# A three-stage front end on one core: adding similarities to their transposes on TensorE, and normalising three of four batches on GpSimd

## The chip, the cores and the metric

The kernel runs on one core of one Trainium2 chip. The metric is the time of one execution on the device, in microseconds (us). In the text PE is TensorE, DVE is VectorE, ACT is ScalarE, POOL is GpSimd and SP is SyncE, whose queue issues most DMAs; PEld is the loading of TensorE's stationary operand.

## The reference, cut to what matters

Four residual blocks follow one another on x of shape (4, 256, 256). The change lies in the first block and in the layer norm that leads into the second:

```python
def layernorm(x): return (x - mean(x)) / sqrt(var(x) + 1e-5)      # over the last axis

# block 1, h = ctx_512 (4, 256, 64), adjacency = layernorm(x)
sim    = h @ Wq.T @ Wk @ h.T / 16                # (4, 256, 256)
keep   = sim >= (76th largest value of its row)
A      = sigmoid(sim) * keep
A      = (A + A.swapaxes(-1, -2)) * 0.5
g      = sigmoid(gamma_raw)
x      = x + (1 - g) * layernorm(x) + g * A

# block 2: the row's best expert of 8, from sigmoid(layernorm(x) @ router_w)
x      = x + route_max * expert(layernorm(x))
# blocks 3 and 4: 16-head attention against ctx_512, then a quantised feed-forward net
```

## The kernel before

All engines have a program of their own, written out by hand; an engine does its instructions in the order written, and waits on counting semaphores where it needs another. Nothing is reordered by a scheduler. The 4 batches of 256 rows make 8 tiles of 128 rows, two to a batch; t is a tile, b a batch.

The front stage, up to about 95 us, runs these in parallel:

- DVE finds each row's 76th largest similarity in `top_k(b)`: 10 rounds of an instruction that takes the 8 largest (L655), with 9 of one that strikes them out (L662), both tiles in turn. It ends with the masked sigmoid `adj` (L676), which raises `adj_ok`. Inside `top_k(b)`, after the round r = 5, stands `new_x(b - 1)`, and after r = 8 `normalize(b - 1)`, both for the batch before; those of the last batch stand behind the loop.
- `new_x(b)` waits for the transposes of `adj` in PSUM (`adjT_ps`), adds `adj` to them into `asum` (two L687), adds half of g times that to x (two L690) and takes mean and variance of the new rows (L636, L637, `stat1_ok`). `normalize(b)` (two L700) waits for the inverse deviation from POOL (`rstd_ok`), writes `ln_sb`, and raises `ln_ok`.
- POOL computes in `base(b)` x + (1 - g) layernorm(x) (L355 to L368), one batch ahead, and in `inv_std` (L355, L356) the inverse deviation.
- PE does products of weights for the later attention (L986 to L1022, spread over the four batches by `HEADS_OF` and `PAIRS_OF`; ACT copies each result out). Between them stand `router(b - 1)` (L1036, transposes of `ln_sb`; L1041, the logits) and `adjacency_T(b)` (L1054, four transposes of `adj`). The order is: weights of batch 0, `adjacency_T(0)`, weights, `router(0)`, `adjacency_T(1)`, weights, `router(1)`, `adjacency_T(2)`, weights, `adjacency_T(3)`, `router(2)`, `router(3)`.
- SP loads the experts' weights: gate once L986 has been copied out (L269), up once L1022 has (L272, `m_ok`), the halves of down after `adj_ok` of all tiles and after the last logits (L276).

Behind the last logits (L1041) come the choice of expert on DVE, a scatter of the 8 tiles to DRAM by POOL (L380), the reading back of sorted rows, the 12 expert slots, then blocks 3 and 4, none of which the change touches.

The wait and the sums in question:

```python
                    if b and r == 5:
                        new_x(b - 1)
                    if b and r == 8:
                        normalize(b - 1)
```

Of the kernel before, what the change touches and what calls it, by code (L numbers as in the profile page):

```python
# [18 lines left out]
P = 128  # L19
B, N, D = 4, 256, 256  # L20
# [26 lines left out]
def program(nc, x, ctx, w0q, w0k, gamma, router, gate_w, up_w, down_w, w1q, kcq, kckv, wqr, wkr, wo,  # L47
            fg, fu, fd, rope_q, rope_k, out, moe_in, moe_out):
    es = ExitStack()
    with es:  # L50
# [3 lines left out]
        def sem(name):  # L54
# [3 lines left out]
        big = sb("big", [P, 3 * 8192])  # L58
# [12 lines left out]
        sig = big[:, 18432:20480].rearrange("p (t m) -> p t m", t=T)  # L71
        adj = big[:, 20480:22528].rearrange("p (t m) -> p t m", t=T)
        left = big[:, 22528:23040].rearrange("p (b m) -> p b m", b=2)
        asum = big[:, 23040:23552].rearrange("p (b m) -> p b m", b=2)
        ctx_sb = big[:, 23552:24064].rearrange("p (t d) -> p t d", t=T)
        rT = big[:, 24064:24576].rearrange("p (c n) -> p c n", c=C)

# [13 lines left out]
        x_sb = sb("x_sb", [P, T, D])  # L91
        ln_sb = sb("ln_sb", [P, T, D])
# [15 lines left out]
        ident = sb("ident", [P, P])  # L108
# [8 lines left out]
        mv = sb("mv", [P, T, 2])  # L117
        rstd = sb("rstd", [P, T])
        veps = sb("veps", [P, T])
        neghalf = sb("neghalf", [P, T])  # L120
        gam = sb("gam", [P, 4])
# [64 lines left out]
        ps = [psum[:, i, :] for i in range(8)]  # L186
# [3 lines left out]
        names = """x_in0 x_in1 ctx_in w0_in gam_in router_in rope_k_in wkr_in w1q_in kcq_in wo_in kckv_in  # L190
            gate_in up_in down_in zero_out ident_ok masks_ok kvr_ok ctxT_ps ctxT_ok g_ps g_ok uT_ps uT_ok
            sim_ps sim_ok sig_ok kvrT_ps kvrT_ok a_ps a_ok wkr_zero wrT_ps wrT_ok fold_ps fold_ok woT_ps woT_ok m_ps m_ok
            gam_ok adj_ok adjT_ps stat_ok base_ok x1_ok stat1_ok rstd_ok ln_ok
            lnT_ps lnT_ok logit_ps route_ok onehot_ok rank_ps pos_ok slot_ok scat_out
            xs_in0 xs_in1 xs_in2 xsT_ps xsT_ok gate_ps up_ps silu_ok hid_ok hidT_ps hidT_ok y_ps ys_ok wst_ok ys_out0 ys_out1
            yg_in0 yg_in1 yg_in2 yg_in3 yg_in4 yg_in5 yg_in6 yg_in7 rope_q_in stat2_ok rstd2_ok ln2_ok ln2T_ps ln2T_ok
# [6 lines left out]
        S = {n: sem(n) for n in names}  # L203

        def link(eng, name, count, ins):

            count[0] += 1
            ins.then_inc(S[name], 1)
            eng.wait_ge(S[name], count[0])
# [8 lines left out]
        def adjT_bank(b):  # L218
            return 7 if b == B - 1 else 2
# [96 lines left out]
        def _(pool):  # L316
            n = [0]
# [35 lines left out]
            def inv_std(t, k=1):  # L353

                link(pool, "pool_step", n, pool.tensor_scalar(veps[:, t:t + k], mv[:, t:t + k, 1], LN_EPS, None, ALU.add))  # L355
                return pool.tensor_tensor(rstd[:, t:t + k], veps[:, t:t + k], neghalf[:, t:t + k], ALU.pow)  # L356
# [14 lines left out]
            for b in range(B):  # L371
                if b + 1 < B:
                    base(b + 1)
                pool.wait_ge(S["stat1_ok"], 2 * b + 2)
                inv_std(2 * b, 2).then_inc(S["rstd_ok"], 1)

            pool.wait_ge(S["zero_out"], 16)
            pool.wait_ge(S["pos_ok"], 1)
# [253 lines left out]
        def _(dve):  # L632
            n = [0]
# [10 lines left out]
            def top_k(b):  # L644

                dve.wait_ge(S["sim_ok"], 2 * b + 2)
                if b:
                    dve.wait_ge(S["adj_ok"], 2 * b)
                at = [None, None]
                for r in range(ROUNDS):  # L650
                    for i in range(2):
                        if at[i]:
                            dve.wait_ge(S["dve_step"], at[i])
                        src = sim[:, 2 * b + i, :] if r == 0 else left[:, i, :]
                        dve.max(out=m8[:, i, :], in_=src).then_inc(S["dve_step"], 1)  # L655
                        n[0] += 1
                        at[i] = n[0]
                    if r < ROUNDS - 1:
                        for i in range(2):
                            dve.wait_ge(S["dve_step"], at[i])  # L660
                            src = sim[:, 2 * b + i, :] if r == 0 else left[:, i, :]
                            dve.match_replace(out=left[:, i, :], in_to_replace=m8[:, i, :], in_values=src,  # L662
                                              imm_value=LOWEST).then_inc(S["dve_step"], 1)
                            n[0] += 1
                            at[i] = n[0]

                    if b and r == 5:
                        new_x(b - 1)
                    if b and r == 8:
                        normalize(b - 1)  # L670
                dve.wait_ge(S["sig_ok"], b + 1)
                for i in range(2):
                    dve.wait_ge(S["dve_step"], at[i])
                    t = 2 * b + i
                    kth = (TOPK - 1) % 8
                    dve.scalar_tensor_tensor(out=adj[:, t, :], in0=sim[:, t, :], scalar=m8[:, i, kth:kth + 1],  # L676
                                             in1=sig[:, t, :], op0=ALU.is_ge, op1=ALU.mult).then_inc(S["adj_ok"], 1)

            def new_x(b):

                dve.wait_ge(S["adjT_ps"], b + 1)
                dve.wait_ge(S["base_ok"], 2 * b + 2)
                dve.wait_ge(S["gam_ok"], 2)
                dve.wait_ge(S["adj_ok"], 2 * b + 2)
                for i in range(2):
                    t = 2 * b + i
                    link(dve, "dve_step", n, dve.tensor_tensor(asum[:, i, :], ps[adjT_bank(b)][:, i * N:(i + 1) * N], adj[:, t, :], ALU.add))  # L687
                for i in range(2):
                    t = 2 * b + i
                    dve.scalar_tensor_tensor(out=x_sb[:, t, :], in0=asum[:, i, :], scalar=gam[:, 3:4],  # L690
                                             in1=x_sb[:, t, :], op0=ALU.mult, op1=ALU.add).then_inc(S["x1_ok"], 1)
                for i in range(2):
                    t = 2 * b + i
                    dve.wait_ge(S["x1_ok"], t + 1)
                    moments(t, "stat1_ok")

            def normalize(b):
                dve.wait_ge(S["rstd_ok"], b + 1)
                for t in (2 * b, 2 * b + 1):
                    dve.tensor_scalar(ln_sb[:, t, :], x_sb[:, t, :], mv[:, t, 0:1], rstd[:, t:t + 1],  # L700
                                      ALU.subtract, ALU.mult).then_inc(S["ln_ok"], 1)
# [13 lines left out]
            def over_t(a):  # L715
# [19 lines left out]
                out=place[:, :, :], in0=over_t(offs[:, :]), scalar=float(BR),  # L735
# [215 lines left out]
        def _(pe):  # L951
# [6 lines left out]
            for b in range(B):  # L958
                for i in range(HALVES):
                    mm = pe.transpose(ps[CTXT_BANK[b]][0:DC, i * P:(i + 1) * P], ctx_sb[:, 2 * b + i, :], ident[:, :])  # L960
                mm.then_inc(S["ctxT_ps"], 1)
            pe.wait_ge(S["g_ok"], 1)
            for b in range(B):
# [5 lines left out]
                for t in (2 * b, 2 * b + 1):  # L969
                    if t >= 3:  # L970
                        pe.wait_ge(S["sim_ok"], t - 2)
                    pe.matmul(ps[5 + t % 3][:, 0:N], uT[:, t * P:(t + 1) * P], ctxT[:, b * N:(b + 1) * N],
                              start=True, stop=True).then_inc(S["sim_ps"], 1)
            pe.wait_ge(S["kvr_ok"], B)
            for t in range(T):
                mm = pe.transpose(ps[t // 4][0:DC, (t % 4) * P:(t % 4 + 1) * P], kvr[:, t, :], ident[:, :])
# [68 lines left out]
            def adjacency_T(b):  # L1045

                pe.wait_ge(S["adj_ok"], 2 * b + 2)
                if b == B - 1:
                    pe.wait_ge(S["m_ok"], PAIRS)
                elif b:  # L1050
                    pe.wait_ge(S["route_ok"], b)
                for i in range(2):
                    for j in range(2):
                        mm = pe.transpose(ps[adjT_bank(b)][:, i * N + j * P:i * N + (j + 1) * P],  # L1054
                                          adj[:, 2 * b + j, i * P:(i + 1) * P], ident[:, :])
                mm.then_inc(S["adjT_ps"], 1)

            pe.wait_ge(S["sim_ok"], T)
            for b in range(B):
# [351 lines left out]
```

## Time and profile before

| | us |
|---|---|
| median of 3 runs | 503.4 (501.82 to 503.95) |
| the profiled execution, its own time | 503.0 |
| its span, first to last instruction | 501.5 |
| PE busy in the span | 416.5 (83%) |
| DVE busy | 343.8 (69%) |
| ACT busy | 248.9 (50%) |
| POOL busy | 152.6 (30%) |

All times of the trace are counted from the start of the span. Busy shares are averages over stages with different limits: the chain that ended last is 67% PE and 20% DVE over the whole span, but nearly all DVE up to about 81 us. Where a group of instructions is shown merged ("x4"), the first number is its start and the second the time from the first's start to the last's end; instructions of PE overlap, so the distance between two starts is shorter than the duration of one.

### The profile page before, as it was taken

To read this page: it belongs to the slowest core of one execution; us is meant where nothing else is said; L and a number is where in the kernel's file an instruction comes from. 1 tells how busy PE (TensorE), PEld (TensorE's weight loads), DVE (VectorE), ACT (ScalarE), POOL (GpSimd) and SP (SyncE) were. 2 spreads that over 40 slices of the span, in tenths; PEclk is the share of its full clock that TensorE was granted. 3 is DMA by queue.
4 is the path that set the end of the run, shared out by engine and by line. 5 is a ranking of instruction groups with operands and counts; after the bars stand their busy time and mean duration, and the time that the engine had idled before them with its cause. 6 is when DMAs were issued, how large, how long until landed. Compare 5 with 4: busy or idle time off the path is not lost.

```text
span 501.5 us, 7796 instructions
## 1 busy us (share of the span) xinstructions
PE 416.5 (83%) x2562; PEld 282.7 (56%) x2566; DVE 343.8 (69%) x854; ACT 248.9 (50%) x653; POOL 152.6 (30%) x246
## 2 busy tenths in 40 slices
PE   5878833219999991679999999999999999889974
PEld 2476623103444440556777777777777776666742
DVE  3999997314444433657777888888888885658774
ACT  3456710102222321016756666666666666657883
POOL 6956421230000005445333334444433331101100
PEclk9999975559999996789999999999999999999996
DMA  6973669740111103700000000000000000000001
GB/s 207 310 204 133 247 216 357 231 143 12 43 45 51 33 23 94 252 0 2 0 1 2 0 2 1 1 1 1 2 1 1 1 1 1 2 0 1 23 25 38
DMA packets 33478, 33.95 MB, mean 68 GB/s; under 512 B 10656, under 2 KB 28320, under 8 KB 33184
## 3 DMA queue, kind: packets, MB, share of 16 engines
q1 hardware_dynamic: 32672, 31.37, 19.7%
q0 software_dynamic: 768, 2.10, 1.2%
q8 instruction: 21, 0.34, 0.3%
q14 instruction: 17, 0.14, 0.1%
HBM read 28.22 MB, written 5.24 MB: 67 GB/s over the span
## 4 chain that ended last, share of the span: by engine, by line
PE 67%; DVE 20%; DMA 4%; issue 3%; ACT 3%; POOL 2%; SPq 0%; DVEq 0%; ACTq 0%; POOLq 0%
PE psum L1186 16%; PE psum L1122 13%; PE psum L1209 7%; PE psum L1198 6%; PE psum L1231 6%; DVE big L662 6%; PE psum L1219 5%; PE psum L1257 5%; DVE m L655 5%; PE psum L1327 2%; DMA big<-moe_out,pos 2%; PE psum L1144 1%; POOL moe_in L380 1%; PE psum L1336 1%; DVE stats L636 1%
## 5 line engine op out<-in xcount | busy, mean ns | idle before, releaser
L1186 PE MATMUL psum<-lnT,a_all 128*128 128x256 f32 x384 | 96.0, 402 | 5.8 <-DVE big L834 5.1
L1186 PEld LDWEIGHTS psum<-lnT,a_all 128*128 128x128 f32 x384 | 73.4, 198 | 27.2 <-issue 14.9
L834 DVE TENSOR_TENSOR big<-psum,rope_sb 128x768 f32<-128x768 f32 x64 | 58.2, 951 | 40.3 <-PE psum L1186 34.6
L399 POOL TENSOR_TENSOR big<-big 64x512 f32<-64x512 f32 x32 | 40.5, 1264 | 121.2 <-DVE big L834 121.1
L539 ACT ACTIVATE ln_sb<-psum,nmax 128x256 f32<-128x256 f32 x128 | 60.1, 481 | 16.5 <-DVE nmax L842 16.5
L851 DVE TENSOR_SCALAR ln_sb<-ln_sb,rsum 128x256 f32<-128x256 f32 x128 | 63.0, 551 | 1.1
L551 ACT COPY big<-psum 128x512 f32<-128x512 f32 x64 | 34.4, 589 | 43.4 <-PE psum L1219 43.4
L842 DVE TENSOR_REDUCE nmax<-psum 128x2 f32<-128x512 f32 x64 | 41.2, 685 | 5.8 <-PE psum L1209 5.5
L1122 PE MATMUL psum<-big,lnT 128*64 x96 | 44.9, 612 | 0.0
L400 POOL TENSOR_TENSOR big<-big 64x512 f32<-64x512 f32 x32 | 40.6, 1269 | 1.9
L1209 PE MATMUL psum<-kvrT,big 64*128 64x256 f32 x256 | 36.3, 402 | 0.5 <-ACT big L530 0.5
L760 DVE COPY wst<-big 128x512 f32 x36 | 13.7, 423 | 31.4 <-PE psum L1124 18.4
L1198 PE MATMUL psum<-big,fold 128*64 128x256 f32 x256 | 34.7, 392 | 0.0
L1231 PE MATMUL psum<-big,kvr 128*64 128x256 f32 x256 | 33.2, 380 | 1.5 <-ACT big L551 1.5
L355 POOL TENSOR_SCALAR veps<-mv 128x1 f32<-128x1 f32 (+1 forms) x24 | 5.4, 226 | 94.9 <-DVE mv L637 87.5
L387 POOL DMA_INDIRECT big<-moe_out,pos x8 | 7.9, 986 | 86.5 <-DMA moe_out<-bufB 84.6
L1219 PE MATMUL psum<-ident,ln_sb 128*128 128x128 f32 x256 | 33.3, 273 | 0.5 <-DVE ln_sb L851 0.5
L1219 PEld LDWEIGHTS psum<-ident,ln_sb 128*128 128x128 f32 x256 | 29.7, 141 | 4.3 <-DVE ln_sb L851 1.1
L1257 PE MATMUL psum<-m_all,big 128*128 128x256 f32 x128 | 30.4, 384 | 0.8 <-DVE big L933 0.8
L655 DVE MAX8 m<-big 128x8 f32<-128x256 f32 x80 | 29.7, 412 | 0.3
L662 DVE MATCH_REPLACE8 big<-m,big 128x256 f32<-128x256 f32 x72 | 28.9, 409 | 0.0
L539 ACT ACTIVATION_READ_ACCUMULATOR ln_sb<-psum,nmax 128x1 f32 x128 | 26.8, 209 | 0.0
(191 smaller groups left out, 781.5 us busy)
## 6 DMA issues: line engine op xcount, KB each, us to landing
big<-in_L_ffn_gate_w_dram SPq DMA_DIRECT2D x1, 4096.0 KB, 14.8
big<-in_L_ffn_up_w_dram SPq DMA_DIRECT2D x1, 4096.0 KB, 14.3
big<-in_L_ffn_down_w_dram SPq DMA_DIRECT2D x2, 2048.0 KB, 8.5
big<-in_L_xattn_Wq_dram SPq DMA_DIRECT2D x1, 2048.0 KB, 13.2
big<-in_L_xattn_Wo_dram SPq DMA_DIRECT2D x1, 2048.0 KB, 10.3
big<-in_L_xattn_w_kc_q_dram SPq DMA_DIRECT2D x1, 1536.0 KB, 17.9
moe_in<-zero SPq DMA_DIRECT2D x1, 1536.0 KB, 6.7
ln_sb<-moe_in SPq DMA_DIRECT2D x12, 128.0 KB, 2.2
```

The source lines that it names most:

```text
L539: act.activation(probs[:, n2, 2 * g + i, :], ps[4 + g][:, i * N:(i + 1) * N], ACT.Exp, bias=nmax[:, n2, 2 * g + i:2 * g + i + 1], accum_ou ...
L655: dve.max(out=m8[:, i, :], in_=src).then_inc(S["dve_step"], 1)
L662: dve.match_replace(out=left[:, i, :], in_to_replace=m8[:, i, :], in_values=src, imm_value=LOWEST).then_inc(S["dve_step"], 1)
L834: ins = dve.tensor_tensor(prod[:, s % 2, at, :], q, rope_sb[:, k], ALU.mult)
L851: ins = dve.tensor_scalar(probs[:, n2, g, :], probs[:, n2, g, :], rsum[:, n2, g:g + 1], None, ALU.mult)
L1122: pe.matmul(out[lo], tokens[:, c * P:c * P + BR], w[:, bass.ds(e, 1), c, :].rearrange("p a i -> p (a i)"), start=first, stop=last)
L1186: mm = pe.matmul(ps[j // 2][:, (j % 2) * N:(j % 2 + 1) * N], a_all[:, p, c, at:at + P], lnT[:, c, b * N:(b + 1) * N], start=(c == 0), stop ...
L1198: mm = pe.matmul(ps[2][g * R:(g + 1) * R, 0:N], fold[:, p, j, g * R:(g + 1) * R], prod[:, n2, units[g], :], start=(j == 0), stop=(j == 1))
L1209: mm = pe.matmul(ps[4 + g][:, i * N:(i + 1) * N], qrT[rows, n2, i * P:(i + 1) * P], kvrT[rows, b * N:(b + 1) * N], start=True, stop=True)
L1219: mm = pe.transpose(ps[6 + k][:, g * P:(g + 1) * P], probs[:, s % 2, g, k * P:(k + 1) * P], ident[:, :])
L1231: mm = pe.matmul(ps[3][g * DC:(g + 1) * DC, 0:N], kvr[:, 2 * b + k, :], probsT[:, k, 2 * g:2 * g + 2, :].rearrange("p g n -> p (g n)"), st ...
L1257: mm = pe.matmul(ps[o_bank(t)][:, 0:D], ctxT_all[:, a, t * P:(t + 1) * P], m_all[:, a, :], start=(a == 0), stop=(a == PAIRS - 1))
```

## The change

`asum` and the two additions on DVE are gone. On PE `adjacency_T(b)` becomes, for each tile, a matrix product of the identity with the tile of `adj` (256 columns), which opens the sum in PSUM, and two products of a block of `adj` with the identity (128 columns each), which add the transposed blocks to it. They are plain fp32 products; before, the four were in TensorE's transposing mode. DVE's L690 reads the sum from PSUM. For batches 0 to 2, the two normalising instructions move from DVE (after r = 8 of the next `top_k`) to POOL, right behind `inv_std`; the last batch's stay on DVE. POOL and DVE both raise `ln_ok`.

```diff
@@ gpsimd
                 pool.wait_ge(S["stat1_ok"], 2 * b + 2)
-                inv_std(2 * b, 2).then_inc(S["rstd_ok"], 1)
+                ins = inv_std(2 * b, 2)
+                if b == B - 1:
+                    ins.then_inc(S["rstd_ok"], 1)
+                else:
+                    link(pool, "pool_step", n, ins)
+                    for t in (2 * b, 2 * b + 1):
+                        pool.tensor_scalar(ln_sb[:, t, :], x_sb[:, t, :], mv[:, t, 0:1], rstd[:, t:t + 1],
+                                           ALU.subtract, ALU.mult).then_inc(S["ln_ok"], 1)
@@ vector
                     if b and r == 5:
                         new_x(b - 1)
-                    if b and r == 8:
-                        normalize(b - 1)
...
-                dve.wait_ge(S["adjT_ps"], b + 1)
+                dve.wait_ge(S["asum_ps"], b + 1)
                 dve.wait_ge(S["base_ok"], 2 * b + 2)
                 dve.wait_ge(S["gam_ok"], 2)
-                dve.wait_ge(S["adj_ok"], 2 * b + 2)
                 for i in range(2):
                     t = 2 * b + i
-                    link(dve, "dve_step", n, dve.tensor_tensor(asum[:, i, :], ps[adjT_bank(b)][:, i * N:(i + 1) * N], adj[:, t, :], ALU.add))
-                for i in range(2):
-                    t = 2 * b + i
-                    dve.scalar_tensor_tensor(out=x_sb[:, t, :], in0=asum[:, i, :], scalar=gam[:, 3:4],
+                    dve.scalar_tensor_tensor(out=x_sb[:, t, :], in0=ps[adjT_bank(b)][:, i * N:(i + 1) * N], scalar=gam[:, 3:4],
                                              in1=x_sb[:, t, :], op0=ALU.mult, op1=ALU.add).then_inc(S["x1_ok"], 1)
...
             def normalize(b):
-                dve.wait_ge(S["rstd_ok"], b + 1)
+                dve.wait_ge(S["rstd_ok"], 1)
@@ tensor
                 for i in range(2):
+                    pe.matmul(ps[adjT_bank(b)][:, i * N:(i + 1) * N], ident[:, :], adj[:, 2 * b + i, :], start=True, stop=False,
+                              skip_group_check=True)
                     for j in range(2):
-                        mm = pe.transpose(ps[adjT_bank(b)][:, i * N + j * P:i * N + (j + 1) * P],
-                                          adj[:, 2 * b + j, i * P:(i + 1) * P], ident[:, :])
-                mm.then_inc(S["adjT_ps"], 1)
+                        mm = pe.matmul(ps[adjT_bank(b)][:, i * N + j * P:i * N + (j + 1) * P],
+                                       adj[:, 2 * b + j, i * P:(i + 1) * P], ident[:, :], start=False, stop=(j == 1),
+                                       skip_group_check=True)
+                mm.then_inc(S["asum_ps"], 1)
```

PE at the last batch, where `adjacency_T(3)` stands between the last weight products (L1022) and `router(2)` (L1036, L1041); L1053 and L1056 are the new lines, `big` holds `adj`:

```order
 L1022 MATMUL psum<-big 64x256 x4
-L1054 MATMUL psum<-ident,big 128x128 x4
+L1053 MATMUL psum<-big,ident 128x256
+L1056 MATMUL psum<-ident,big 128x128 x2
+L1053 MATMUL psum<-big,ident 128x256
+L1056 MATMUL psum<-ident,big 128x128 x2
 L1036 MATMUL psum<-ident,ln_sb 128x128 x4
 L1041 MATMUL psum<-router_sb,big 128x8 x4
```

Four instructions become six; the same happens in the other three batches.

DVE in `top_k(1)`, from round 5 to the masked sigmoid, before:

```order
L687 TENSOR_TENSOR big<-psum,big 128x256 [waits gam_ok,adj_ok,base_ok,adjT_ps]
L687 TENSOR_TENSOR big<-psum,big 128x256 [waits dve_step]
L690 SCALAR_TENSOR_TENSOR x_sb<-big,gam,x_sb 128x256 [waits dve_step]
L690 SCALAR_TENSOR_TENSOR x_sb<-big,gam,x_sb 128x256
...
L662 MATCH_REPLACE big<-m,big 128x256 [waits dve_step] x2
L700 TENSOR_SCALAR ln_sb<-x_sb,mv,rstd 128x256 [waits rstd_ok]
L700 TENSOR_SCALAR ln_sb<-x_sb,mv,rstd 128x256
L655 MAX m<-big 128x8 [waits dve_step] x2
```

and with the change (its L661, L668 and L680 are the lines L655, L662 and L676 of before):

```order
L690 SCALAR_TENSOR_TENSOR x_sb<-psum,gam,x_sb 128x256 [waits gam_ok,base_ok,asum_ps]
L690 SCALAR_TENSOR_TENSOR x_sb<-psum,gam,x_sb 128x256
...
L668 MATCH_REPLACE big<-m,big 128x256 [waits dve_step] x2
L661 MAX m<-big 128x8 [waits dve_step] x2
L680 SCALAR_TENSOR_TENSOR big<-big,m 128x256 [waits dve_step,sig_ok]
```

Four instructions have left DVE in each of the three later `top_k`; the wait on PE stands at the same place.

POOL after the statistics of batch 0's new rows, with the change (L380 is the new line; before, L356 of this group was followed directly by the next tile's L355):

```order
L354 TENSOR_SCALAR veps<-mv 128x2 [waits stat1_ok]
L355 TENSOR_TENSOR rstd<-veps,neghalf 128x2 [waits pool_step]
L380 TENSOR_SCALAR ln_sb<-x_sb,mv,rstd 128x256 [waits pool_step]
L380 TENSOR_SCALAR ln_sb<-x_sb,mv,rstd 128x256
L354 TENSOR_SCALAR veps<-mv 128x1 [waits stat_ok]
```

Two instructions of 128x256 stand ahead of `base(2)`, and likewise ahead of `base(3)`; batch 2's stand ahead of the last `inv_std`.

## Rows read from the trace of the kernel before

**Rows 1.** The chain that ended last, in order of time: start, duration, what.
```profile
42.00 1.06 DVE ln_sb L700 x2
...
60.43 1.06 DVE ln_sb L700 x2
...
78.85 0.64 DVE ln_sb L700 x2
...
83.07 0.88 DVE x_sb L690 x2
...
88.77 1.89 PE psum L1041 x8
...
107.60 2.15 DMA ln_sb<-moe_in
...
111.81 1.05 PE psum L1122
...
446.12 3.45 PE psum L1257 x16
```

**Rows 2.** Timeline of DVE: start, duration, line, operation, operands, idle before.
```profile
34.83 0.88 DVE L687 TENSOR_TENSOR big<-psum,big 128x256 f32<-128x256 f32 x2
35.74 0.88 DVE L690 SCALAR_TENSOR_TENSOR x_sb<-big,gam,x_sb 128x256 f32<-128x256 f32 x2
...
71.69 0.87 DVE L687 TENSOR_TENSOR big<-psum,big 128x256 f32<-128x256 f32 x2
...
80.08 0.86 DVE L676 SCALAR_TENSOR_TENSOR big<-big,m 128x256 f32<-128x256 f32 x2
82.15 0.88 DVE L687 TENSOR_TENSOR big<-psum,big 128x256 f32<-128x256 f32 x2 [1.21 <-PE psum L1054]
```

**Rows 3.** Timeline of PE, same columns, 34 to 84 us.
```profile
34.18 0.60 PE L1054 MATMUL psum<-ident,big 128*128 128x128 f32 x4
...
41.30 0.71 PE L1004 MATMUL psum<-bufA 128*128 128x128 f32 x4
...
47.62 0.63 PE L1054 MATMUL psum<-ident,big 128*128 128x128 f32 x4 [0.36 <-ACT route L448]
...
61.55 0.66 PE L1036 MATMUL psum<-ident,ln_sb 128*128 128x128 f32 x4 [0.22 <-DVE ln_sb L700]
...
64.30 0.63 PE L1054 MATMUL psum<-ident,big 128*128 128x128 f32 x4 [0.36 <-ACT route L448]
...
67.68 0.65 PE L1022 MATMUL psum<-big 128*64 128x256 f32 x4 [0.56 <-ACT m_all L476]
81.00 1.12 PE L1054 MATMUL psum<-ident,big 128*128 128x128 f32 x4 [12.66 <-DVE big L676]
81.91 1.06 PE L1036 MATMUL psum<-ident,ln_sb 128*128 128x128 f32 x4
```

**Rows 4.** Groups by line, 20 to 90 us: busy, mean ns, idle before.
```profile
L1004 PE MATMUL psum<-bufA 128*128 128x128 f32 x32 | 5.7, 300 | 1.2 <-ACT bufA L469 0.2
...
L1054 PE MATMUL psum<-ident,big 128*128 128x128 f32 x16 | 3.0, 317 | 13.4 <-DVE big L676 12.7 <-ACT route L448 0.7
```

**Rows 5.** Stretches: length, busy of PE, PEld, DVE, ACT, POOL, PE clock, DMA.
```profile
69.50:70.00 0.50, 0.00 (x0) 0.00 (x0) 0.50 (x5) 0.00 (x0) 0.00 (x0) 0.78 0.14 53
...
114.00:114.50 0.50, 0.50 (x4) 0.14 (x2) 0.00 (x0) 0.00 (x0) 0.00 (x0) 0.84 0.00 0
```

**Rows 6.** Timeline of POOL after the statistics of batch 0.
```profile
38.11 0.73 POOL L356 TENSOR_TENSOR rstd<-veps,neghalf 128x2 f32<-128x2 f32 x1
...
43.90 1.63 POOL L365 TENSOR_SCALAR ln_sb<-x_sb,mv,rstd 128x256 f32<-128x256 f32 x1
```

**Rows 7.** SP's queue: issue of the loads of the experts' weights.
```profile
68.77 0.37 SPq L272 DMA_DIRECT2D big<-in_L_ffn_up_w_dram  x1
...
80.97 10.07 SPq L276 DMA_DIRECT2D big<-in_L_ffn_down_w_dram  x2
```

**Rows 8.** The page's list of DMA issues: size, time from issue to landing.
```profile
big<-in_L_ffn_up_w_dram SPq DMA_DIRECT2D x1, 4096.0 KB, 14.3
```

## What the change does to the time, predicted before it ran

> **What bounds the kernel now.** I read the chain that ended last first. Up to 81 us it is DVE with hardly a gap: each `top_k` runs into the next, and the small jobs that stand between its rounds, the L700 pairs among them, are links of the chain [rows 1]. What DVE sheds there moves the end of the front stage by as much, if nothing else takes its place. Then comes a tail in which the engines hand over to one another: adj, PE's L1054, DVE's L687 and L690, POOL, L700, PE's L1036 and L1041 [rows 1 to 3]. After it everything hangs on the last logits, so a shift there is handed on unchanged. The second view is PE's timeline: how late are its results for DVE? The sum of batch 0 is nearly late already: L1054 starts at 34.18, ends at 34.78, and DVE begins with its result at 34.83 [rows 2, 3]. At the last batch DVE waits 1.21 us for it [rows 2]. The third is PE's clock: it falls at about 69.8 us (0.78 on average in 69.5 to 70), after PE's weight products ended at 68.34 (81.00 less 12.66 idle) [rows 3, 5], so the last L1054 runs at 1.2 GHz, half of the full 2.4.
>
> **Off DVE.** The two L687 take 0.91 us from their start to that of L690 (34.83 to 35.74) [rows 2]. Three pairs lie inside `top_k` 1 to 3: 2.73 us. The L700 pairs take 1.06, 1.06 and 0.64 us on the chain [rows 1]: 2.76 us. Together 5.49. The fourth L687 pair lies in the tail, another 0.91. L690 reads PSUM instead of SBUF; L687, which does too, takes as long as it [rows 2], so nothing is added.
>
> **Onto PE.** A plain fp32 product shows in the trace as two matmul records, a transpose as one: L1004 has 32 records for 16 products, L1054 16 for 16 transposes [rows 4]. Eight products of 256 columns (L1257, x16) take 3.45 us at the full clock, 0.216 a record [rows 1]. Four transposes at half clock are 0.91 us apart from the next group (81.00 to 81.91) [rows 3], 0.228 each, so 0.114 at the full clock. For a plain record of 128 columns the near rows give 0.114 (if it streams like a transpose) to 0.137 (L1004: 0.71 less its mean of 0.30, over three) [rows 3, 4]. A batch is two products of 256 columns and four of 128: 4 x 0.216 + 8 x 0.114 to 0.137 = 1.8 to 2.0 us, where it was 0.46. I take 1.8, nearer the streaming rate since the loads of the operands can hide under the wide records: 1.34 us more a batch at the full clock, and 3.6 instead of 0.91 at half.
>
> The rows thus make a plain product twice as dear as a transpose of as many columns: two records against one, each at the same 0.11 us for 128 columns. The Trainium skill puts it higher: FP8 and Floating Point Precision (TensorE Precision Notes) gives true fp32 four passes through the array, and TensorE: Matmul & The Clock Gate (Terms) calls the transposing mode four times faster for fp32. What four would do is the second rival.
>
> **Where PE now is late.** Batch 0: 34.18 + 1.8 + a tail of 0.14 (0.60 less 0.46) = 36.12, where DVE wants it at 34.83 [rows 2, 3]: a new stall of 1.29 us, with `top_k(1)` queued behind it. Batch 1 isn't late: PE starts at 47.62 + 1.34 and is done by 50.9; DVE, 18.4 us after batch 0 by its regular beat (71.69 less 34.83, halved), wants it at 53.26 - 0.91 - 1.06 + 1.29 = 52.6. Batch 2: PE has been given 2.68 more, less the 0.22 that it waited for L700 at 61.55 [rows 3]: start 64.30 + 2.46 = 66.76, done 68.70. DVE is there at 71.69 - 2 x 0.91 - 2 x 1.06 + 1.29 = 69.04. It just fits, by 0.34.
>
> **The tail.** `adj` of the last batch is done at 80.94 - 5.49 + 1.29 = 76.74 [rows 2]. PE's weight products end at 68.34 + 2.46 + 1.34 = 72.1 [rows 3], 4.6 us before; the idle time that brought the clock down before was 1.5 us, so I take half clock. The sum is ready at 76.80 + 3.6 + 0.24 (tail of 81.00 to 82.15 less 0.91) = 80.64, and L690 starts there instead of at 83.07 [rows 1 to 3]: 2.43 us earlier. So of 5.49 + 0.91 us taken off DVE, 1.29 goes into the stall of batch 0 and 2.7 into the last one. `router(2)`, which used to be behind L1054, follows the longer sum: from 80.4 its transposes, copy and logits take about 3.8 (0.91, two hand-overs with a copy, 1.89) [rows 1, 3], done at 84.2, just when the last L700 (3.9 after L690) lets `router(3)` start. That hides it, by some 0.3.
>
> **Onto POOL.** Two L365 of 1.2 to 1.6 us [rows 6] per batch, some 3.9 us after the statistics with `inv_std`. Batch 2's are done at 75, and PE asks at 80.4; in batches 0 and 1 PE is still at weights. `base(3)` is pushed by them, and is due only at the last `new_x`. Nothing here is on the path: the chain of DVE no longer waits on POOL in batches 0 to 2. POOL's scatter is queued behind, but waits for positions anyway.
>
> **Loads.** SP issues the up weights when PE's weight products are out: 68.77 + 3.8 = 72.6 [rows 7]. They land 14.3 us later [rows 8], at 87; half of down is queued at 76.8, the other at 90.67 - 2.4 = 88.3. By the same rate, 2 MB take some 7 to 9 us: by 97 all is there, and the slots begin at 107.6 - 2.4 = 105.2 [rows 1]. Eight us of cover; if that were gone, each us late would cost one.
>
> **The sum.** 503.0 (the profiled execution's own time, 1.5 above its span) - 2.43 = **500.6 us**. The median of the runs is 0.4 above that execution; against it the same step would give 501.0. A measurement of this kernel can tell some 0.5% (2.5 us) from no change, so the forecast lies on that edge.
>
> **Rivals.**
> *The clock rises in the sum (500.0 to 497.4).* At 111.81 plain products began at half clock, and the clock rose near 114.2, 2.4 us on [rows 1, 5]; during the transposes and narrow logits of 81 to 91 it didn't. The new sum is 3.6 us of plain products. Rising 2.4 us into it saves 0.6; if it holds through `router(3)`, half of 0.91 + 1.89, another 1.4; a clock that hadn't fallen at all saves 1.8 + 1.4. Against it: after the sum PE has gaps again. TensorE: Matmul & The Clock Gate in the Trainium skill (Part 4, PE-mode transpose) says that transposing does not engage the full clock, which would make the replacement by plain products a gain here; no row tells transposes from short work.
> *Plain products cost far more than transposes (509.2).* Let a plain product take r times a transpose of as many columns; the sum above is r = 2. The stall of batch 0 is 0.9r - 0.51, that of batch 2 is 1.8r - 3.94 once positive, the last sum 1.8r; together L690 moves by -7.83 + 2.7r + the stall of batch 2. It decides from r = 2.6 on; with r = 4 it is +6.2: slower. Against it stand the record counts and spacings of L1004 and L1257 [rows 1, 4]; for it, that the new mix of operands, the identity and `adj` in turn, was not seen. By the two pages named above r would be 4.
> *They cost no more than transposes (497.9).* r = 1: -5.13. Against: the same counts.
> *POOL slows DVE (503.6).* L700 took 1.06 while POOL worked and 0.64 alone [rows 1]. If all of DVE went so beside POOL's six new instructions (8 us), 3.2 us would be lost, and the gain with it. For `top_k` nothing shows it: its beat is regular though POOL works in part of each batch only.
>
> **Chances.** Forecast 0.55 (its own range 499.8 to 502.2, up by 0.7 for 2.0 us a batch with batch 2 late); clock 0.20; as transposes 0.08; POOL 0.09; r near 4 or late loads 0.05; the rest, stages behind falling otherwise against the clock, 0.03. The range 498.2 to 502.9 leaves out under 2 in 10. Faster by over 0.5% (below 500.9) takes 0.30 of the forecast, the clock and the transposes: 0.57; slower by as much 0.05; within 0.38.
>
> **What would show it.** Right: 12 records of PE a batch instead of 4, 1.8 us apart from the next; DVE idle 1.3 us before its first L690 and 3.9 before its last, none or a few tenths before the third; L700 once; masked sigmoid of the last batch at 76.7; first slot at 105.2. Wrong: 6 records a batch; a stall at batch 2 of over a us; a granted clock at full in 77 to 81; L655 or L662 longer beside POOL; PE waiting for POOL at a router; a load that lands after 105.

## The result, and the profile after

| | before | with the change |
|---|---|---|
| median of 20 runs, us | 503.49 (501.48 to 504.10) | 501.24 (498.73 to 504.57) |
| ratio, 95% interval | | 0.9959 (0.9944 to 0.9974) |
| profiled execution, its span, us | 501.5 | 500.5 |

The change is worth 2.1 us by the ratio, 0.41%: clear of noise, and under the 0.5% that the prediction took as the least that can be told from no change. The forecast was 500.6, with a range of 498.2 to 502.9. The two profiled executions themselves differ by 1.1 us (503.0 and 501.9). The runs spread more than before (5.8 us between the ends, where it was 2.6); that will matter.

DVE's timeline after, at the end of `new_x` and `top_k` (start, duration, idle before in brackets):

```profile
35.91 0.88 DVE L690 SCALAR_TENSOR_TENSOR x_sb<-psum,gam,x_sb 128x256 f32<-128x256 f32 x2 [0.92 <-PE psum L1056]
...
52.46 0.87 DVE L690 SCALAR_TENSOR_TENSOR x_sb<-psum,gam,x_sb 128x256 f32<-128x256 f32 x2
...
70.00 0.88 DVE L690 SCALAR_TENSOR_TENSOR x_sb<-psum,gam,x_sb 128x256 f32<-128x256 f32 x2 [0.92 <-PE psum L1056]
...
76.83 0.86 DVE L680 SCALAR_TENSOR_TENSOR big<-big,m 128x256 f32<-128x256 f32 x2
81.57 0.88 DVE L690 SCALAR_TENSOR_TENSOR x_sb<-psum,gam,x_sb 128x256 f32<-128x256 f32 x2 [3.88 <-PE psum L1056]
```

Set beside [rows 2]: the L687 are gone, batch 0's L690 comes at 35.91 where L687 came at 34.83, and the masked sigmoid of the last batch starts at 76.83 instead of 80.08, 3.25 us earlier. But DVE now waits for PE three times, 5.7 us in all, where it had waited once for 1.2. L690 of the last batch, at 83.07 before [rows 1], is at 81.57: 1.5 us are left.

PE's timeline, the sums of batches 0, 1 and 3, and what follows each (in batch 0, L986; in batch 1, too; in batch 3, `router(2)`):

```profile
33.95 0.59 PE L1053 MATMUL psum<-big,ident 128*128 128x256 f32 x2
34.38 0.61 PE L1056 MATMUL psum<-ident,big 128*128 128x128 f32 x4
34.83 0.60 PE L1053 MATMUL psum<-big,ident 128*128 128x256 f32 x2
35.26 0.61 PE L1056 MATMUL psum<-ident,big 128*128 128x128 f32 x4
35.71 3.91 PE L986 MATMUL psum<-big 128*128 128x192 f32 x20
...
48.56 0.67 PE L1053 MATMUL psum<-big,ident 128*128 128x256 f32 x2 [0.36 <-ACT route L454]
49.06 1.01 PE L1056 MATMUL psum<-ident,big 128*128 128x128 f32 x4
...
51.58 4.38 PE L986 MATMUL psum<-big 128*128 128x192 f32 x20
...
77.75 1.22 PE L1053 MATMUL psum<-big,ident 128*128 128x256 f32 x2 [4.38 <-DVE big L680]
...
81.32 1.06 PE L1036 MATMUL psum<-ident,ln_sb 128*128 128x128 f32 x4
```

Batch 0 takes 1.76 us (33.95 to 35.71), batch 3 takes 3.57 at half clock. Batch 1 takes 3.02 although the clock was up when it began. The stretches say why (columns as in [rows 5]):

```profile
45.50:49.00 3.50, 2.46 (x18) 1.83 (x15) 3.50 (x16) 1.34 (x4) 3.13 (x6) 1.00 0.00 0
49.00:52.40 3.40, 3.40 (x15) 3.19 (x14) 3.40 (x15) 0.00 (x0) 0.58 (x1) 0.52 0.00 0
```

Behind the gaps of `router(0)`, in which PE waits for ACT's copy (0.67 and 0.36 us), the clock fell to 1.2 GHz for 49.1 to 52.5 us, in the middle of work. What stands there on PE is later by 1.2 us at the sum and by 0.5 at L986 (4.38 for 3.91), and arrives late at batch 2. The kernel before has the same gaps (0.68 and 0.36), was busy on PE for the same 2.46 us of the first stretch, and kept its clock:

```profile
45.50:49.00 3.50, 2.46 (x19) 2.38 (x19) 3.50 (x16) 0.83 (x3) 1.69 (x3) 1.00 0.00 0
49.00:52.40 3.40, 3.40 (x22) 2.80 (x21) 3.40 (x15) 2.46 (x10) 0.00 (x0) 1.00 0.00 0
```

So the gaps alone do not decide it; more on this below.

The chain and the stretches behind the front stage, after:

```profile
103.70 2.40 DMA moe_in<-ln_sb,pos
106.12 2.00 DMA ln_sb<-moe_in
```

```profile
102.00:103.00 1.00, 0.00 (x0) 0.00 (x0) 0.00 (x0) 0.00 (x0) 0.69 (x2) 0.50 1.06 385
103.00:104.00 1.00, 0.00 (x0) 0.00 (x0) 0.00 (x0) 0.00 (x0) 0.69 (x2) 0.50 0.60 231
113.00:113.50 0.50, 0.50 (x2) 0.00 (x0) 0.00 (x0) 0.00 (x0) 0.00 (x0) 0.50 0.00 0
```

The rows are read back at 106.12, 1.5 us before the 107.60 of [rows 1]. The DMA engines are full up to 103.5, just when the last scatter is issued; before, the share was 0.65 in 102 to 103 and 0.25 in 103 to 104, with the last scatter at 105.18. At the first slot, PE is still at half clock at 113.5, 3.4 us after its first plain product (110.1); before it was 2.4 us from the first product to the rise. The transposes behind the first slot's products (L1147, L1144 before) start at 116.53, 0.9 us before the 117.44 of before, so some 0.6 us of the 1.5 are given back here, and the span is shorter by 1.0.

### The profile page after: what moved, and what is told of

It reads as the page before. It is cut to its first block, busy times and chain, and to the rows that moved or that the text cites. A ratio compares the mean times of both kernels' runs of the same rounds, so it can differ in the third digit from the quotient of the medians.

```text
span 500.5 us, 7852 instructions
## 1 busy us (share of the span) xinstructions
PE 423.8 (85%) x2598; PEld 289.4 (58%) x2598; DVE 338.0 (68%) x840; ACT 248.7 (50%) x653; POOL 158.6 (32%) x252
## 2 busy tenths in 40 slices
DMA packets 33478, 33.95 MB, mean 68 GB/s; under 512 B 10656, under 2 KB 28320, under 8 KB 33184
## 4 chain that ended last, share of the span: by engine, by line
PE 77%; DVE 7%; ACT 6%; DMA 4%; issue 3%; POOL 2%; SPq 0%; DVEq 0%; ACTq 0%; POOLq 0%
PE psum L1189 17%; PE psum L1125 13%; PE psum L1212 7%; PE psum L1201 6%; PE psum L1234 6%; PE psum L1222 6%; PE psum L1260 5%; PE psum L986 3%; PE psum L1330 2%; DMA big<-moe_out,pos 2%; PE psum L972 2%; PE psum L1147 1%; POOL moe_in L386 1%; PE psum L1339 1%; PE psum L1053 1%
## 5 line engine op out<-in xcount | busy, mean ns | idle before, releaser
L1189 PE MATMUL psum<-lnT,a_all 128*128 128x256 f32 x384 | 94.8, 398 | 5.6 <-DVE big L834 4.9
L661 DVE MAX8 m<-big 128x8 f32<-128x256 f32 x80 | 29.7, 412 | 0.3
L668 DVE MATCH_REPLACE8 big<-m,big 128x256 f32<-128x256 f32 x72 | 28.9, 409 | 0.0
```

The source lines that it names most:

```text
L1189: mm = pe.matmul(ps[j // 2][:, (j % 2) * N:(j % 2 + 1) * N], a_all[:, p, c, at:at + P], lnT[:, c, b * N:(b + 1) * N], start=(c == 0), stop ...
```

## The experiments

Each kernel was timed beside the kernel before on the same chip. `PE_SUM` and `POOL_NORM` name the batches whose sum stands on TensorE and whose normalisation stands on GpSimd; the change is (0, 1, 2, 3) and (0, 1, 2), the kernel before is () and (). Idle products, where there are any, write into a bank that nobody reads. Gains against the kernel before are taken from the ratio, which can differ from the quotient of the medians by some 0.2%.

My theory: the normalisation gives the gain, the sum on TensorE gives and takes alike, by waiting at batch 0 and at half clock at batch 3. The rivals: the gain is the sum's, or the pieces hide elsewhere.

### The two halves apart

```diff
-PE_SUM, POOL_NORM = (0, 1, 2, 3), (0, 1, 2)
+PE_SUM, POOL_NORM = (), (0, 1, 2)
```

> Only the second half of the change: the normalisation of batches 0 to 2 on GpSimd, the sum still on VectorE, transposes as before. My theory (VectorE's chain shortens by the three L700 pairs, 1.06 + 1.06 + 0.64 us, and nothing new is late): 2.8 us less than before, 500.7 us, about half a us below the whole change. Rival 1 (the gain of the change comes from the sum on TensorE): no change, 503.5. Rival 2 (GpSimd beside VectorE slows it): 503.5 or more, with L655 and L662 above their 0.41 us.

Measured: 500.0 us, ratio 0.9926 (0.9912 to 0.9941), 3.7 us less than before, and less than the whole change: the two intervals do not touch, if barely (0.9941 and 0.9944). Both rivals fall. DVE's round beside POOL's new instructions is as long as ever, in this kernel

```profile
L664 DVE MAX8 m<-big 128x8 f32<-128x256 f32 x69 | 25.6, 412 | 0.3
```

(the group of 20 to 84 us; before, its mean is 413 ns). The gain is 0.9 us larger than my 2.8, just outside the interval. The profile has the 2.8 nearly: from the first addition of batch 0 to the first of batch 3 it is 44.74 us (35.51 to 80.25) instead of 47.32 (34.83 to 82.15), 2.6 less. What goes beyond it can lie in code that no edit touches. Behind the expert slots, the feed-forward weights are asked for at

```profile
197.34 0.38 SPq L307 DMA_DIRECT2D big<-in_L_ffn_w_gate_dram  x1
195.86 0.38 SPq L309 DMA_DIRECT2D big<-in_L_ffn_w_gate_dram  x1
199.56 0.38 SPq L309 DMA_DIRECT2D big<-in_L_ffn_w_gate_dram  x1
```

before, here, and in e2 below; from there to the end of the span it took 304.2, 304.4 and 301.5 us, and over all 14 profiles 301.4 to 304.4. The half-clock stretches fall differently there (in 215 to 220 us the granted clock was 0.66 before and 1.00 in e3). So two executions can differ by up to 3 us behind the stages of this change, which is as much as most of the effects below; why the clock falls as it does there is open.

```diff
-PE_SUM, POOL_NORM = (0, 1, 2, 3), (0, 1, 2)
+PE_SUM, POOL_NORM = (0, 1, 2, 3), ()
```

> Only the first half: the sum on TensorE in all four batches, all normalisations on VectorE. My theory: 3.64 us go off VectorE (4 x 0.91), 1.1 us come back as its wait at batch 0 and 2.7 us as the longer sum at half clock at the last batch; first L690 of the last batch at 83.2 instead of 83.1 us, total 503.6, no change. Rival (plain products as cheap as transposes, or hidden): 500 to 501.

Measured: 503.53 us, ratio 0.9998 (0.9982 to 1.0014). No change, as expected. Its L690 of the last batch, and the wait before it (83.2 was forecast; a stall of 0.42 us at batch 2 is part of the rest):

```profile
83.91 0.88 DVE L701 SCALAR_TENSOR_TENSOR x_sb<-psum,gam,x_sb 128x256 f32<-128x256 f32 x2 [3.85 <-PE psum L1070]
```

So half the change is worth more than the whole. The halves give 3.7 and 0.1 us, together 3.8, and the change gives 2.1: 1.7 us get lost in their meeting (by the three intervals, 0.4 to 3.0). My reading is that PE's lead shrinks without harm when only DVE is made faster, and is used up when PE is made later as well: the stall at batch 2 is 0.42 us in e2, 0.92 in the change, and none in e1.

### The sum where TensorE has lead

```diff
-PE_SUM, POOL_NORM = (0, 1, 2, 3), (0, 1, 2)
+PE_SUM, POOL_NORM = (1, 2), (0, 1, 2)
```

> Normalisation on GpSimd as in the change, but the sum on TensorE only in batches 1 and 2, where TensorE has lead; batches 0 and 3 keep transposes and the additions on VectorE. My theory: 2.76 + 2 x 0.91 = 4.6 us off VectorE, no wait at batch 0, last batch as before: 498.9 us, faster than the change by 2.3. At batch 2 the sum is ready at about the time at which VectorE wants it (0 to 0.1 us to spare), so a half-clock stretch of TensorE before it costs up to 1 us. Rival (the sum on TensorE is dear everywhere): near 500.7, the time of the normalisation alone.

Measured: 498.01 us, ratio 0.9884 (0.9867 to 0.9901), clearly better than the change and than the normalisation alone. It is 2.0 us below e1, where two pairs of additions off DVE are 1.8, and 0.9 below my 498.9, as e1 was below its forecast. PE's clock did not fall near 49 us in this profile, and no wait of DVE but the old one of 1.21 us is left:

```profile
69.41 0.87 DVE L701 SCALAR_TENSOR_TENSOR x_sb<-psum,gam,x_sb 128x256 f32<-128x256 f32 x2
...
78.30 0.88 DVE L697 TENSOR_TENSOR big<-psum,big 128x256 f32<-128x256 f32 x2 [1.21 <-PE psum L1072]
```

### Without the first, and without the last

```diff
-PE_SUM = (0, 1, 2, 3)
+PE_SUM = (1, 2, 3)        # e5
+PE_SUM = (0, 1, 2)        # e6
```

> The whole change except batch 0, whose sum stays on VectorE (transposes and two additions). My theory (at batch 0 the change trades 0.91 us of additions for 1.1 us of waiting): only 0.2 us better than the change by the wait itself, up to 0.9 more where a half-clock stretch of TensorE had made batch 2 late, since TensorE is 1.3 us earlier there: 500.2 to 501.0. Rival (the wait at batch 0 was hidden or not real): 502.1, the additions back for nothing.

Measured: 499.87 us, ratio 0.9938 (0.9917 to 0.9960). The rival's 502.1 is ruled out. The median is a little below my 500.2 to 501.0, and 1.1 us below the change by the ratio, but the intervals overlap, so that a price of the sum at batch 0 isn't resolved. The profiles have two parts of it. The stall that I reckoned with depends on when DVE arrives, which no edit here sets: of the seven profiles with that sum on TensorE, DVE waited for it in four (1.25, 0.92, 0.84 and 0.48 us), and in the other three it came later than the sum. And in e5's profile PE's clock did not fall near 49 us, and nothing is waited for at batch 2.

> The whole change except batch 3, whose sum stays on VectorE. My theory (the last sum costs 3.57 us at half clock where the transposes cost 0.91, and saves 0.91 of additions): 1.75 us better than the change, 499.5 us; VectorE's wait before its last batch back at 1.2 us. Rival (the longer sum hides behind the last router): 501.2 or above.

Measured: 500.54 us, ratio 0.9945 (0.9926 to 0.9965), and my 499.5 was missed by one us, in spite of a shorter front (the last L701 starts at 79.66, 1.9 us before the change's L690): the last scatter was issued at 101.78, 1.9 us before the change's. The profile shows where it went:

```profile
101.78 4.45 DMA moe_in<-ln_sb,pos
...
106.25 1.97 DMA ln_sb<-moe_in
```

```profile
103.00:104.00 1.00, 0.00 (x0) 0.00 (x0) 0.00 (x0) 0.00 (x0) 0.00 (x0) 0.50 1.10 377
104.00:105.00 1.00, 0.00 (x0) 0.00 (x0) 0.00 (x0) 0.00 (x0) 0.00 (x0) 0.50 0.58 219
```

The scatter took 4.45 us to land instead of 2.40, and the rows were read back at 106.25, no earlier than with the change. The DMA engines were full up to 104.4, with the second half of down and the rope tables. These follow the up weights, which SP asks for only when PE's weight products are out (74.49 here, 68.77 before, 73.81 with the change). A second bound had come up behind the first: a front end that is earlier on DVE but later on PE meets its own loads.

### The clock in the last sum

```diff
             def adjacency_T(b):
+                if b == B - 1:
+                    pe.wait_ge(S["a_ok"], HEADS)
+                    for _ in range(4):          # idle, into a bank that nobody reads
+                        pe.matmul(ps[0][:, :], ident[:, :], kvr512, start=True, stop=True)
                 pe.wait_ge(S["adj_ok"], 2 * b + 2)
```

> The whole change, plus 4 idle products (fp32, 512 columns, into an unused bank, about 3.5 us at the full clock) on TensorE between its last weight products and the last sum, in its idle time, so that its clock is still at the full 2.4 GHz there. My theory (the last sum costs 3.6 us because the clock is at half): the sum takes 1.8 us, and 1.8 us are saved against the change, 3.2 if the clock lasts through the last router: 498 to 499.4. Rival (the sum is bound by something other than the clock): as the change, 501.2.

Measured: 500.11 us, ratio 0.9937 (0.9918 to 0.9956), overlapping with the change's: my 498 to 499.4 was missed, and 1.1 us by the ratio where I expected 1.8 is not resolved. The mechanism is there to the tenth: the sum takes 1.86 us (77.74 to 79.60) where it took 3.57, and the last L690 (here L701) starts at 79.80, 1.77 us earlier.

```profile
73.29 3.70 PE L1058 MATMUL psum<-kvr,ident 128*128 128x512 f32 x8
77.74 0.70 PE L1072 MATMUL psum<-big,ident 128*128 128x256 f32 x2 [0.75 <-DVE big L685]
...
79.60 0.60 PE L1047 MATMUL psum<-ident,ln_sb 128*128 128x128 f32 x4
...
83.72 1.12 PE L1047 MATMUL psum<-ident,ln_sb 128*128 128x128 f32 x4 [1.78 <-DVE ln_sb L711]
```

The last router ran at half clock again (1.12). And of the 1.8 us one was given back where e6 lost its own:

```profile
101.92 3.44 DMA moe_in<-ln_sb,pos
...
105.37 2.05 DMA ln_sb<-moe_in
```

### The fall of the clock in the middle

```diff
                 mm.then_inc(S["lnT_ps"], 1)
+                if b < 2:
+                    pe.wait_ge(S["a_ok"], 11 if b == 0 else HEADS)
+                    pe.matmul(ps[0][:, 0:384], ident[:, :], kvr384, start=True, stop=True)   # idle
                 pe.wait_ge(S["lnT_ok"], b + 1)
```

> The whole change, plus one idle fp32 product of 384 columns (0.65 us) on TensorE in each of the first two routers, in the gap in which it waits for the copy of ln_sb's transposes. Theory A (the clock falls to half in 49 to 52.4 us because TensorE is idle in the router's gaps, and that makes the sum of batch 2 late by 0.9 us): no fall there, VectorE doesn't wait at batch 2, 500.3 to 500.6 us and less spread than the change's 498.7 to 504.6. Theory B (the fall has another cause, or costs nothing): clock and time as in the change, 501.2, or some tenths more for the products.

Measured: 499.09 us, ratio 0.9937 (0.9914 to 0.9959). The interval overlaps the change's, so the time alone doesn't settle it. The profile fits theory A, as far as one execution can: the sum of batch 1 takes 1.8 us (48.66 to 50.48), and DVE does not wait at batch 2.

```profile
46.40 0.81 PE L995 MATMUL psum<-kvr,ident 128*128 128x384 f32 x2
...
48.66 0.67 PE L1072 MATMUL psum<-big,ident 128*128 128x256 f32 x2 [0.36 <-ACT route L457]
...
50.48 2.69 PE L1001 MATMUL psum<-big 128*128 128x192 f32 x14
```

Over all profiles, without these idle products in the routers' gaps the clock fell near 49 us in 7 of 11, with them in none of 3. In the six with the sum on TensorE in which it fell, DVE waited at batch 2, by 0.4 to 1.6 us (0.92 in the change); where it didn't fall, DVE never waited there. This is where the forecast's batch 2, with its 0.34 us to spare, went, and it may be a source of the wider spread.

There is a pattern in the eleven. With batch 0's sum on TensorE the clock fell in 6 of 6 (the change, e2, e4, e6, e9, e10). Without it, it fell in 1 of 5: in the normalisation alone, where it cost nothing, since PE had lead, but not in the kernel before, e3, e5 and e8. So the first sum seems to cost more than its own stall: the fall comes with it, and makes the sum of batch 2 late. Of the three kernels with idle products only e7 has the first sum, so it alone tests them against this fall. All this is a count of single executions, and how the first sum brings the fall about is not shown.

### The loads out of the way

```diff
             for s in range(SLOTS - 1):
                 ...
                 slot_out(s, s % 2)
+                if s < 8:
+                    rope_in(s)        # the eight loads that stood ahead of the wait for the scatter
```

> As e6_sum_not_in_last (sum on TensorE in batches 0 to 2), but the eight loads of the rope tables (0.75 MB, needed only at 206 us) are issued one by one behind the results of the expert slots, not ahead of the scatter. Theory (the loads keep the DMA engines full up to 104.3 us in e6, so the last scatter took 4.45 us to land instead of 2.40): it lands in 2.4 again, the rows are read back 2 us earlier, 498.5 to 499.2 us against e6's 500.5. Rival (that landing was chance, or the scatter is slow for another reason): 500.5 as e6.

Measured: 499.9 us, ratio 0.9931 (0.9908 to 0.9953). The landing is as the theory has it, 2.39 us for a scatter issued at 102.13, with a DMA share of 0.49 in 100 to 101 and 0.35 in 103 to 104:

```profile
102.13 2.39 DMA moe_in<-ln_sb,pos
...
104.54 2.04 DMA ln_sb<-moe_in
```

In time it is 0.6 us better than e6, not the 1.3 to 2 that were expected, and the intervals overlap. So the late landing went when the loads were moved, in one profile against one; its average price is not shown, and e8 below has a late landing without full engines.

> The whole change with the same later loads of the rope tables. Theory (in the change the loads end at 103.5 us, just when the last scatter is issued at 103.7; in executions in which TensorE runs a stretch at half clock before the up weights are asked for, they end later and delay the scatter): median 0.3 to 0.8 us below the change's 501.24, its slow executions gone, 500.4 to 500.9. Rival (its spread comes from the clock alone): 501.2.

Measured: 500.28 us, ratio 0.9940 (0.9919 to 0.9962), against the change's 0.9959: in the direction of the theory, not resolved. Its profile had the longest of the waits at batch 2, 1.59 us.

> All that the runs so far speak for: normalisation on GpSimd, sum on TensorE in batches 1 and 2 only, an idle product in the gap of the first two routers, rope tables loaded later. Theory (e3 at 498.0 had no wait of VectorE left in its profile, its loads ended at 101.5 with the last scatter issued at 101.3): 497.0 to 497.8, the smallest time of all. Rival (nothing left to gain there, or the tables disturb the slots): 498.0 or above.

Measured: 498.24 us, ratio 0.9911 (0.9884 to 0.9938). No better than the sum in the middle alone; my 497.0 to 497.8 was missed: what I thought was left to gain there is not there, or is smaller than this measures.

### Half clock at the first expert slot

```diff
                       skip_group_check=True).then_inc(S["rank_ps"], 1)
+            filler(14)       # idle products of 512 columns; 17 in e12
```

> The fastest version so far (normalisation on GpSimd, sum on TensorE in batches 1 and 2 only), plus 14 idle fp32 products of 512 columns on TensorE between the ranks of the rows and the first expert slot, a stretch of 15 us in which it is idle, so that its clock is at 2.4 GHz when the slots begin. My theory (the slots begin at half clock for 2.4 to 4 us, in which all waits on TensorE): 1.2 to 2.0 us less than without, 496.0 to 496.8 us. Rival (the first slots are bound by the staging of weights on VectorE): no change, 498.0; if the products end too late: up to 1 us more.

Measured: 500.02 us, ratio 0.9947 (0.9928 to 0.9966), where without them it was 498.01. The products ended at 103.0, and PE was wanted only at 107.1, when the clock had fallen again. So it didn't test what it was meant to. The last scatter also took 3.54 us to land, though the loads had mostly ended:

```profile
101.33 3.54 DMA moe_in<-ln_sb,pos
...
101.00:102.00 1.00, 1.00 (x3) 0.38 (x2) 0.00 (x0) 0.00 (x0) 0.69 (x2) 1.00 0.57 215
```

In e3 a scatter issued at the same 101.33, beside a share of 0.65 in 101 to 102, landed in 2.40. So full engines are not the only thing that delays it. Why e8's runs are slower than e3's beyond that landing is open.

> As e11, plus 17 idle products of 512 columns before the first slot (in e8 14 of them ended at 103.0 us, 4 us before TensorE was wanted, and the clock had fallen again). Theory (first slot at half clock for some 4 us, TensorE-bound): they end near 105.5 us, the clock is up at the first slot or comes up sooner, 1 to 2 us less than e11. Rival: the short transposes and waits ahead of the slot let the clock fall all the same, as e11.

Measured: 496.85 us, ratio 0.9876 (0.9853 to 0.9899). Now the clock is up when the slot begins: eight pairs of products take 3.5 us (106.94 to about 110.4) where e11's were at half clock up to 111. The transposes of L1174 behind them start at 111.45; e11's (L1173) at 113.71, 2.3 us later, though its first slot began at 105.37 against 105.52 here.

```profile
88.55 16.94 PE L1000 MATMUL psum<-kvr,ident 128*128 128x512 f32 x34
105.52 0.41 PE L1135 MATMUL psum<-ident,ln_sb 128*128 128x128 f32 x2
...
106.94 0.64 PE L1152 MATMUL psum<-big,lnT 128*64 x1
```

This is the smallest median of all, 6 us or 1.2% below the kernel before. Against e11 it is 1.4 us lower, as forecast; the intervals overlap (0.9884 to 0.9938 there), so for the median it is not resolved, while the two profiles show the mechanism. Without idle products, which only keep the clock up, the best is the sum in the middle, at 498.01; its interval and e12's overlap. The half clock at the first slot takes back part of every earlier gain: e3 read its first rows 3.85 us before the kernel before did (103.75 for 107.60), and was 2.3 us ahead at the transposes behind the first slot (115.17 for 117.44).

## Why the prediction was right, and which of its steps missed

- **Off DVE, 5.49 us.** Right: the masked sigmoid of the last batch starts 3.25 us earlier, and with DVE's two new delays (L690 1.1 us later than L687 was at batch 0, 0.9 of waiting at batch 2) that makes 5.3.
- **The price of a sum.** Right: 1.76 and 3.57 us, where 1.8 and 3.6 stood. Two records for a plain product, one for a transpose, at one rate: r = 2. With it fall the rivals at r = 1 and r = 4. By the rows a plain product takes four cycles for each column (2 x 0.216 us for 256 columns at 2.4 GHz), a transpose two (0.228 us for 128 columns at 1.2 GHz). The Trainium skill's four passes for true fp32 (FP8 and Floating Point Precision, TensorE Precision Notes) agree with the first. The factor of four for transposing in TensorE: Matmul & The Clock Gate (Terms) does not agree with the second: here it is two. So the four passes did not imply r = 4.
- **The wait at batch 0.** L690 was forecast 1.29 us behind the old start, and came 1.08 behind it, as PE came to the sum 0.23 us earlier. DVE's wait itself was 0.92, as DVE too was some 0.15 later than before.
- **Batch 2 just fits.** Missed. The sum was reckoned at the full clock throughout, and 0.34 us was all the room. The clock fell for 3.4 us in the middle of the stage, as it did in every profile with the first sum on TensorE and no idle products in the routers, and DVE waited 0.92. This is what the forecast's 80.64 for the last L690 lacks to the 81.57 measured.
- **The tail.** Right: DVE waited 3.88 us (3.9 forecast), at half clock; `router(2)` hid behind L700, 0.55 us before it was wanted. The first rows were read back at 106.12, though, not at 105.2: the 0.9 of batch 2.
- **POOL.** Right: two instructions took 2.44 us, none late, and DVE's rounds no longer. (That rival's 503.6 should be 503.8 by its own terms, 500.6 + 3.2.)
- **Eight us of cover for the loads.** Missed, in two terms. The weights were not there by 97: the second half of down, issued at 89.18, took 11.6 us instead of 7 to 9 and landed at 100.8; the first had landed only at 94.1 (77.7 and 16.4).

```profile
L275 SPq DMA_DIRECT2D big<-in_L_ffn_down_w_dram x2: 368/850/1333, 77.7 to 89.2; - x2
DMA to landing us min/median/max: 11.6/14.0/16.4
```

  That left 5 us of cover and did no harm. And I had left out the eight rope tables behind them in the same queue, which keep the DMA engines full up to 103.5, where the last scatter goes out at 103.7. In the profile of the change the scatter landed in its usual 2.40 us; in those of e4, e6 and e8 it landed 1 to 2 us late.
- **The clock as a rival.** The sum did not raise the clock in the profile of the change. In that of e2 the clock rose at 83.7, 3.6 us after the sum's start and right at its end (its `router(2)` transposes take 0.62 instead of 1.06). Of the Trainium skill, TensorE: Matmul & The Clock Gate (Part 4: PE-mode transpose) says that transposing does not engage the full clock. That is consistent with both; no run here separates transposes from other short work.
- **The total.** Forecast 2.4 us less, measured 2.1 by the ratio and 1.1 between the two profiled executions. That the figure is so near is in part luck. Batch 2 was left out, at 0.9 us; the half clock at the first slot took back some 0.6 more; against them stands that normalisation alone was worth 3.7 and not 2.8 us. Whether late scatters cost the change anything in its other executions is not shown.

## What to carry to other kernels

Split a change that has two halves before judging it: here one half was worth 3.7 us alone, the other nothing, and together they were worth 2.1; the profiles show a lead that the second half used up and the first needed. Move work onto another engine only at the places where it has lead, by a count made place by place, and with the clock that it may have there rather than its best one. And follow every queue that a delayed engine releases (here SP's) to the last transfer in it, not only to the one that is waited for.

## What the runs showed of the hardware that I had not expected

- The clock of TensorE can fall in the middle of a busy stage: in the change it was granted at 1.0 in 45.5 to 49.0 us, with PE busy for 2.46 of 3.5 us, and at half in the 3.4 us behind. The kernel before, as busy in the same stretch, kept it. With one idle product of 384 columns in each router's gap it stayed up in 3 of 3 profiles.
- A scatter by GpSimd that was issued while other loads kept the DMA engines full for 2 us more (e4 and e6, share 1.0 to 1.1, 330 to 377 GB/s) landed in 3.44 and 4.45 us instead of 2.40. In e8 one took 3.54 at a share of 0.57, for which no cause is shown.
- From the issue of the up weights it was some 30 us until the DMA engines had done with up, down and the tables, in each of the nine profiles behind the kernel before that have the tables ahead of the scatter (e2: 76.1 to 105.6; change: 73.8 to 103.4; e1: 70.3 to 100.2). In the kernel before it was some 34 (68.8 to 102.6).
- At half clock a plain fp32 product with 128 columns took 0.43 us (L1056, two products in 78.76 to 79.62) and a transpose of the same size 0.23 (L1054 before, four in 81.00 to 81.91).
